# A different placement of fill-in steps between attention and expert iterations of a four-layer decoder

## The edit

Only the numbers in PLACES differ: the same steps are issued with the same operands, in another order among each other. No instruction is added or removed.

```diff
--- before.py
+++ after.py
@@ -114,50 +114,50 @@
 PAIRS = B // 2
 HP = PAIRS // 2
 PLACES = {
-    "A0 input, half 1": [0, 0],
-    "A0 queries keys values, half 1": [1, 1, 2],
-    "taps, bias, low rank": [3, 3, 4, 5],
-    "M1 first weights": [6],
+    "A0 input, half 1": [0, 1],
+    "A0 queries keys values, half 1": [3, 3, 3],
+    "taps, bias, low rank": [4, 4, 4, 4],
+    "M1 first weights": [1],
     "X0 keys 0": [4, 5],
     "A0 output, X0 queries 0": [7, 7, 8, 9, 10],
-    "X0 values 0": [8],
+    "X0 values 0": [7],
     "X0 keys 1": [8, 9],
     "A0 output, X0 queries 1": [11, 12, 13, 13, 14],
-    "X0 values 1": [12],
-    "small L0 L1, half 0": [18, 19, 20, 21, 22, 23, 23, 24, 25, 26, 27, 28, 30, 30, 31, 32, 33, 34, 35, 36, 37],
-    "M1 first splits": [22, 23, 25],
-    "small L0 L1, half 1 begins": [22, 23, 24, 25, 27, 28, 29, 30, 31, 32, 33, 34, 35, 36, 37],
-    "M1 gates, half 0": [1],
-    "small L0 L1, half 1 goes on": [3, 4, 5, 6, 7, 8, 9, 10],
-    "padding mask": [5],
-    "M1 gates, half 1": [1],
+    "X0 values 1": [11],
+    "small L0 L1, half 0": [19, 20, 21, 22, 23, 24, 24, 25, 26, 26, 27, 28, 30, 30, 31, 31, 31, 31, 32, 33, 33],
+    "M1 first splits": [21, 21, 23],
+    "small L0 L1, half 1 begins": [22, 23, 24, 25, 27, 28, 28, 29, 30, 31, 32, 33, 37, 38, 39],
+    "M1 gates, half 0": [2],
+    "small L0 L1, half 1 goes on": [1, 3, 4, 6, 7, 8, 9, 9],
+    "padding mask": [0],
+    "M1 gates, half 1": [0],
     "A2 input, half 0": [3, 4, 5, 6, 7, 8, 9, 10],
-    "A2 input, half 1": [0, 0, 1, 1, 2, 3, 3, 4],
-    "small L2, half 0": [8, 8, 9, 10, 11, 12, 13, 14, 15, 16, 17, 18, 19, 20],
-    "M2 first splits": [12, 15, 15],
+    "A2 input, half 1": [0, 1, 2, 2, 3, 4, 4, 7],
+    "small L2, half 0": [7, 7, 8, 10, 11, 12, 13, 14, 15, 16, 17, 18, 19, 21],
+    "M2 first splits": [15, 18, 18],
     "small L2, half 1 begins": [12, 13, 14, 15, 16, 17, 18, 19],
-    "M2 gates, half 0": [1, 4, 4],
-    "small L2, half 1 goes on": [3, 4, 5, 6, 7, 8],
-    "L3 constants": [7, 8, 10, 10, 11, 12],
+    "M2 gates, half 0": [2, 4, 5],
+    "small L2, half 1 goes on": [3, 4, 5, 6, 9, 9],
+    "L3 constants": [4, 8, 10, 10, 13, 13],
     "M2 gates, half 1": [1, 2, 3],
     "A3 norm, half 0": [3, 4, 5, 6],
-    "A3 input, quarter 0": [8, 8, 9, 9, 9, 9, 10, 10, 10, 11, 11, 12, 12, 12],
-    "A3 input, quarter 1": [16, 16, 17, 17, 17, 17, 18, 18, 18, 19, 19, 19, 20, 20],
-    "A3 norm, half 1": [0, 0, 1, 1],
-    "key mask": [0],
+    "A3 input, quarter 0": [8, 8, 9, 10, 10, 10, 11, 14, 14, 14, 14, 15, 15, 15],
+    "A3 input, quarter 1": [17, 17, 18, 18, 19, 19, 19, 19, 19, 19, 19, 19, 20, 20],
+    "A3 norm, half 1": [0, 0, 0, 1],
+    "key mask": [2],
     "A3 input, quarter 2": [1, 1, 1, 2, 2, 2, 2, 2, 3, 3, 3, 3, 3, 3],
-    "A3 input, quarter 3": [3, 3, 3, 3, 4, 4, 4, 4, 4, 5, 5, 5, 5, 5],
-    "X3 clear values 0": [6],
-    "A3 output, X3 input, half 0": [8, 8, 9, 9, 10, 10],
-    "X3 clear values 1": [8],
-    "A3 output, X3 input, half 1": [12, 12, 13, 13, 14, 14],
+    "A3 input, quarter 3": [3, 3, 3, 3, 4, 4, 4, 5, 5, 5, 5, 5, 5, 5],
+    "X3 clear values 0": [7],
+    "A3 output, X3 input, half 0": [9, 9, 10, 10, 10, 10],
+    "X3 clear values 1": [6],
+    "A3 output, X3 input, half 1": [12, 12, 13, 13, 14, 15],
     "last norm, half 0": [18, 19, 20, 21, 22],
     "last gates 0": [22],
-    "last norm, half 1": [23, 23],
-    "last pair 2": [24],
-    "last pair 3": [25],
+    "last norm, half 1": [22, 22],
+    "last pair 2": [23],
+    "last pair 3": [24],
     "last pair 4": [26],
-    "last sums": [27],
+    "last sums": [30],
 }
```

## The program it belongs to

```python
x = x + L0_attn(layernorm(x), ...)          # A0: 16 heads of 8, causal, low-rank q and kv
x = x + L0_xattn(ctx, layernorm(x), ctx)    # X0: 16 heads, relative bias
x = x + L0_ffn(layernorm(x), ...)           # x @ (W + up @ (lora_up @ (lora_down @ down))) + b
x = x + L1_attn(layernorm(x), ...)          # causal convolution along the batch axis, silu
x = x + L1_xattn(layernorm(x), ctx, ctx)    # relu(q k) v, one head
x = x + L1_ffn(layernorm(x), ...)           # M1: 8 experts of 256, top 2, all computed
x = x + L2_attn(layernorm(x), ...)          # A2: own layer norm; heads(xn) + xn
x = x + L2_xattn(layernorm(x), ctx)         # one head, softmax
x = x + L2_ffn(layernorm(x), ...)           # M2: 8 experts of 512, top 2, with a capacity
x = x + L3_attn(layernorm(x), ...)          # A3: 16 heads of 64, rotary, causal
x = x + L3_xattn(layernorm(x), ctx, ctx)    # X3: 16 heads of 8, padding mask
x = x + L3_ffn(layernorm(x), ...)           # 512 wide, rounded activations, ternary weights
```

## Where the time went without the edit

| | |
|---|---|
| median of 3 runs | 742.49 us (740.79 to 743.2) |
| profiled execution | 744.21 us, its span 742.4 us |
| TensorE (PE) busy | 584.2 us, 79% |
| VectorE (DVE) busy | 497.7 us, 67% |
| ScalarE (ACT) busy | 305.9 us, 41% |
| GpSimd (POOL) busy | 122.9 us, 17% |
| mean granted TensorE clock | 0.897 |

### Profiler output for the unedited kernel

How to read it: one execution, slowest core, us unless ns; L and a number is a source line. 1 busy time by engine, 2 the same in 40 slices (tenths; PEclk the granted TensorE clock), 3 DMA queues, 4 the chain that set the end, 5 groups by cost and what they waited for, 6 DMA issues and landing times. The chain is left out here.

```text
span 742.4 us, 13987 instructions
## 1 busy us (share of the span) xinstructions
PE 584.2 (79%) x5668; PEld 443.7 (60%) x5668; DVE 497.7 (67%) x1124; ACT 305.9 (41%) x550; POOL 122.9 (17%) x90
## 2 busy tenths in 40 slices
PE   4796896247998968747899989987987879889744
PEld 2354565136787845536778867775864657766522
DVE  4478677766658577755784473959457677649875
ACT  3454442114334426424233344444334353436346
POOL 3001102301223210140222231111121011510000
PEclk9989999567999979968999999999999898999955
DMA  9002000000131130100122212533004220000000
GB/s 340 36 8 80 2 2 2 0 1 14 51 100 51 43 114 2 44 1 1 43 72 89 95 44 73 135 98 93 1 6 107 62 57 2 2 2 2 2 1 29
DMA packets 17302, 35.40 MB, mean 48 GB/s; under 512 B 1747, under 2 KB 12118, under 8 KB 16982
## 3 DMA queue, kind: packets, MB, share of 16 engines
q1 hardware_dynamic: 17238, 34.50, 15.4%
HBM read 25.58 MB, written 0.52 MB: 35 GB/s over the span
## 5 line engine op out<-in xcount | busy, mean ns | idle before, releaser
L595 PE MATMUL score<-parts 128*128 128x512 f32 x576 | 160.5, 416 | 11.5 <-DVE pw L1251 5.4
L1251 DVE TENSOR_TENSOR pw<-score,pT 128x512 f32<-128x512 f32 x96 | 65.9, 688 | 89.4 <-ACT pT L1483 89.2
L595 PEld LDWEIGHTS score<-parts 128*128 128x128 f32 x576 | 105.0, 195 | 31.9 <-DVE pw L1251 5.2
L1483 ACT ACTIVATE pT<-score 128x512 f32<-128x512 f32 x96 | 57.2, 597 | 156.9 <-PE score L595 156.9
L595 PEld LDWEIGHTS ptb<-moe,pw 128*128 128x128 f32 x768 | 99.7, 193 | 8.1 <-issue 2.4
L595 PE MATMUL ptb<-moe,pw 128*128 128x128 f32 x768 | 101.4, 277 | 0.0
L1575 POOL TENSOR_TENSOR parts<-moe,parts 128x512 fp32r<-128x512 f32 (+1 forms) x32 | 58.4, 1824 | 194.5 <-ACT parts L1471 194.4
L1545 POOL TENSOR_TENSOR rstd<-ve,mhalf 128x4 f32<-128x4 f32 x28 | 29.0, 1037 | 278.0 <-DVE ve L1048 278.0
L1417 ACT ACTIVATE pw<-pw 128x1024 f32<-128x1024 f32 x40 | 42.3, 1057 | 73.7 <-DVE pw L984 73.6
L1411 ACT ACTIVATE pT<-ptb 128x512 f32<-128x512 f32 x80 | 43.8, 594 | 47.5 <-PE ptb L753 47.2
L601 PE MATMUL unit<-sA,y 128*128 128x128 f32 x96 | 21.0, 361 | 49.3 <-DVE y L1054 33.8
(11 more groups left out here) (211 smaller groups left out, 874.7 us busy)
## 6 DMA issues: line engine op xcount, KB each, us to landing
moe<-in_w SPq DMA_DIRECT2D x16, 768.0 KB, 4.3
vb<-km SPq DMA_DIRECT2D x64, 128.0 KB, 2.4
moe<-in_w SPq DMA_DIRECT2D x16, 384.0 KB, 3.2
moe<-in_w3qkv SPq DMA_DIRECT2D x1, 1536.0 KB, 6.5
sB<-in_packB SPq DMA_DIRECT2D x1, 1024.5 KB, 9.3
sA<-in_packA SPq DMA_DIRECT2D x1, 899.5 KB, 5.2
km<-in_wf SPq DMA_DIRECT2D x1, 768.0 KB, 4.2
x<-in_x SPq DMA_DIRECT2D x2, 256.0 KB, 4.3
```

The costliest lines, as they stand in the source:

```text
L595: return nc.tensor.matmul(o, l, r, start=first, stop=last, **kw)
L1251: v.tensor_tensor(pr[:, k % 4, :], score[k % 2][:, 512:1024], sg[:, k % 2, :], ALU.mult)\
L1483: a_.activation(sg[:, k % 2, :], score[k % 2][:, 0:512], ACT.Silu).then_inc(silued, 1)
```

## Forecast, written ahead of the run

The prediction took TensorE as busy in the expert stages, so order pays only in the chains between them. Terms for A2's end, A2's beginning and ahead of M1, 3.5 + 1.5 + 1.5 = 6.5 us, gave 736.0 us, range 729 to 742.

## On the chip

Change in run time: -4.4%.

The changed kernel took 710.89 us (median of 5 runs, 709.3 to 712.29) beside 742.49 us for the kernel before (740.79 to 743.57): a ratio of 0.9563, 95% interval 0.9537 to 0.9588, or 31.6 us less. The prediction said 736.0 us, 729 to 742.

A forecast was written before the change was run, and what follows sets the result against it.

The forecast's parts named there:

- A2's end: End of A2: M2's first split moves behind GpSimd's residual add, add and transposes about 5 us earlier; counted 3.5 us.
- a second collision: A2's end: both splits fall behind half 0's norm powers; a stretched four applies may occur again, costing 2 us.
- A2's beginning: Start of A2: an apply and its wait no longer stand ahead of the first softmax; counted 1.5 us.
- Ahead of M1: Before M1: half 0's relu block runs together, convolution work stays, only the last hand-over shortens; counted 1.5 us.
- A0, forecast at nothing: A0's start: nothing put in the sum; with A3's inputs it may gain or lose 2 us.
- The case against: A0's late inputs stall TensorE 5 us, the second split's collision eats A2's gain, A3's inputs come late: 746 us.
- the expert stages keep TensorE busy: Expert stages: order pays only in the chains between them, where TensorE idles; no term in the sum for M2.
- A3, forecast at nothing: A3's inputs: nothing put in the sum; with A0's start they may gain or lose 2 us.
- The last steps keep their order: Kernel's very last steps: order unchanged, as no pair's work lies between them; no term in the sum.

## Review

### Why the prediction was right about the way and wrong about the size

The main cause of the 31.6 us is in-order waiting at four places that have nothing to do with each other: an engine came to a step whose input was not ready, and work behind it that was ready stood still. The edits at those places together (A0's inputs and the low-rank steps, M2's first weight splits, the fill-in steps of M2's first half, one quarter of A3's inputs) took the kernel from 744.07 to 719.46 us (four runs, 715.8 to 728.06; ratio 0.9667, 0.9577 to 0.9757) and the profiled span from 742.4 to 714.0, where the full change has 709.1. By stage: 7 to 8 us ahead of X0, 6.7 in A2, 7.5 in M2, 9.0 in A3. The prediction summed 6.5 us, and had terms only for A2 and for the steps ahead of M1. What it got wrong is that it put nothing for A0, M2 and A3, which hold 23.9 of the 30.6 us.

- **A2's end, forecast at 3.5 us: right mechanism, too small.** GpSimd's split of a weight stood ahead of a residual add, and TensorE waited 6.76 us for it. With only the two splits moved the wait was 1.60 us and that stage shrank from 79.8 to 73.2 us. The term counted 5 us for the wait, where 5.2 went, and took off 1.5 for a second collision of a split with the norm's applies and for other work in the way. There was no second one: the later split merely took the place of the one before, and the applies took 3.13 us once, as they had. Nor had it a term for the clock, which had fallen to 0.50 behind the wait: two groups of transposes there took 1.11 and 1.06 us, and 0.66 each once the wait was short. In the kernel with that edit alone, 2.9 us went back in M2, 1.6 of it a block of matmuls that ran at a granted clock of 0.66 instead of 1.00; the full change does not show it.
- **A2's beginning, forecast at 1.5 us: the wait shrank and the stage did not.** TensorE's wait for the softmax went from 5.34 to 3.10 us. Yet A2 took 73.1 us with all its rows moved and 73.2 with the splits alone: what the earlier softmax gained was lost again within the stage. TensorE was busy there for 51.7 us at a granted clock of 0.84 with all rows moved, and for 48.0 us at 0.88 with the splits alone, for the same matmuls; why the clock was lower was not isolated. This term failed.
- **Ahead of M1, forecast at 1.5 us from a shorter last hand-over: right.** From the transposes after the first convolution to M1 took 31.7 us, and 33.4 to 33.6 in seven traces with the old order. TensorE's waits for the convolution and for half 0 did not shrink (8.28 us before, 6.34 and 4.45 after), but M1's first matmul came 0.76 us after the convolution's transposes and not 4.04. This was not tried alone.
- **A0, forecast at nothing, "may gain or lose 2 us": the first large miss, 7.4 us.** The trace of the kernel before shows VectorE standing 6.26 us for the keys of half 1 at 28.80, with the second pair's scores ready. No term was made of it. Moving those inputs alone gave 2.4 us (ratio 0.9967, 0.994 to 0.9994; the medians differ by 1.6), because TensorE then waited in the low-rank product instead; moving the low-rank steps alone gave a ratio of 0.9974 (0.9942 to 1.0006). Together they brought X0 to 69.2 us, where four traces with the old order there have 75.1 to 78.5, 76.8 on average: 7.6 us. The case against, that late inputs would stall the scores that use them by 5 us, did not come: with the full change the keys were spread by 31.3 us instead of 30.1, and those scores (from 33.60) waited for nothing.
- **M2, forecast at nothing, as "the expert stages keep TensorE busy": the step that failed most plainly, 7.5 us.** A stage that is busy on average (TensorE 38.59 of 40 us from 400 to 440) was held up at two steps of its first half: gate-and-up results came 2.27 us apart, but once 6.92 and once 6.03 us, the second in part because the clock fell to 0.58 behind a wait of 1.83 us. With only the fill-in steps of its first half moved the kernel took 737.45 us (ratio 0.993, 0.9896 to 0.9964), and the stage 190.6 us instead of 198.0. Part of it is a port: VectorE's split of y took 2.46 us beside GpSimd's weight split and 0.69 away from it. The Trainium skill, "SBUF — State Buffer", section "SBUF: two separate sides", says that VectorE and GpSimd share a pair of ports that one instruction holds until it is done, VectorE needing it, among other cases, when it has two SBUF inputs and GpSimd reads SBUF. The trace agrees: this VectorE instruction reads two such tiles, began 0.47 us after GpSimd's (372.75 and 372.28) and ended 0.55 us after it (375.21 and 374.66).
- **A3, forecast at nothing, "may gain or lose 2 us": the largest, 9.0 us.** Projections of a later quarter stood ahead of the value matmuls of an earlier pair and waited 2.94 us for ScalarE to empty two banks, and eight matmuls behind the wait ran at a granted clock of 0.54, in 3.55 us instead of 1.99. Moving two groups of one quarter by one iteration gave 738.55 us (ratio 0.993, 0.9907 to 0.9952) and 6.5 us in the stage. The other 2.5 us lie in rows that were not tried alone.
- **The last steps keep their order: right.** The last 81 of the 771 steps in the list are the same in both kernels, and the two last stages took 84.6 us before and 84.0 after.

A rival to all of this is the clock: the mean granted clock rose from 0.897 to 0.910. But TensorE's busy time fell by 9.3 us only, and the rest of the 33.3 us is its idle time. In the kernel before, three of the places named show the order of events: TensorE stood idle first, and the matmuls behind the wait ran at 0.50 (A2's end), 0.58 (M2) and 0.54 (A3), about 0.9, 1.3 and 1.6 us longer than at full clock. So part of the 9.3 us follows from the shorter waits; how much of the rest does stays open. Some 7 of the 9.3 us lie in A3, where the granted clock rose from 0.90 to 0.97. The clock alone does not shorten that stage: in a kernel with the old rows there, TensorE was busy in it for 93.8 us at 0.93 and not 96.3 at 0.90, and it took 115.5 us beside 115.6.

### What to carry to other kernels

Where every engine follows one static list, look for places where an engine waits while its own next steps are ready, stage by stage, also in stages that are busy on average; a row of the timeline with a long wait in brackets and a ready step behind it is the price of the order. A link of a dependent chain wants a piece of unrelated work between it and the next link on every engine it crosses. A wait of TensorE can cost more than it lasts, because the matmuls behind it may run at the lower clock: at A2's end 5.2 us less waiting made the stage 6.6 us shorter. Relieving one wait may only lead to the next one: with A0's inputs alone X0 began at 74.7 us and with the low-rank steps alone at 74.8, hardly outside the 75.1 to 78.5 of the old order, and with both at 69.2.

### What was not expected of the hardware

The same instructions in the same order did not take the same time in each trace: X0 began at 75.1 to 78.5 us in four kernels that are alike up to there, and with A3's quarter alone moved, A2 to M2, which that edit does not touch, took 82.0 us instead of 79.8. The granted clock of that stage was 0.79 there and 0.83 in the kernel before, and TensorE was busy for 53.1 and 50.1 us. One place shows the clock at it: 16 matmuls took 1.95 us where the granted clock of their stretch was 1.00 (2.4 GHz), and 3.57 us where it was 0.66, a mean of both levels (1.2 and 2.4 GHz), in a kernel in which only earlier work had moved. The Trainium skill, "TensorE: Matmul & The Clock Gate", section "What's actually happening", says that a gate sets the clock by how busy TensorE has been, and that the place where it changes varies from run to run. The traces agree. Not all of the scatter shows in the granted clock: ahead of X0, two matmuls of a projection at 21.7 us took 1.97 us in the kernel before and 1.07 in one with the same order, with a granted clock of 1.00 on record in both; why stays open. A stage's length from one trace is good to 2 or 3 us only: M2 to A3 took 195.2 to 200.9 us in the five kernels that keep its order.
